# First attention stage of an eight-stage kernel: x loaded ahead of the context, scores ahead of values, heads ahead of gates

## The chip, the core and the metric

The kernel runs on one core of a Trainium2 chip. The core has TensorE (matmuls), VectorE, ScalarE, GpSimd and SyncE, each with its own instruction queue, and 16 transfer (DMA) engines that the queues of SyncE and ScalarE feed. The metric is the device time of one execution in microseconds (us), median of several runs.

## What is computed

Eight layers follow one another on x of shape (8, 128, 256): four attention layers and four feed-forward layers, each added to x after a layer norm. The change touches the first. All operands are 32-bit floats.

```python
# x: layer norm of x (8,128,256); k = v = ctx; 2 heads of width 128
Q, K, V = (einsum('bshd,hde->bshe', t, Wh) for t in (xh, kh, vh))
scores = einsum('bshe,bthe->bhst', Q, K) / sqrt(128)
masked = scores * Dn[None]                          # decay masks
A = maximum(abs(masked.sum(axis=0)), 1.0)           # summed over the batch
O = einsum('hst,bthe->bshe', A, V).reshape(b, s, dim)
Y = (O - mean(O)) / sqrt(var(O) + 1e-3) * gn_gamma + gn_beta
W = relu(x @ wg_w)
x = x_before + (W * Y) @ wo_w
```

The second layer is a feed-forward layer whose two weight matrices (w_fc, w_proj) are scaled by their largest magnitude and rounded to an 8-bit float grid. The first stage prepares that rounding while it computes the attention.

## The kernel before

The program is written out by hand, engine by engine. Each stage is a block in which every engine has a list of instructions, and semaphores say who waits for what; between stages all engines meet at a barrier. Nothing reorders the work: the order in the code is the order on the engine.

The first stage is `l0_attention`. x, context and results live in tiles of 128 partitions (positions) by 8 batches by 256. PS is the PSUM memory with eight banks, 128 x 512 each. A product of 32-bit floats takes two passes on TensorE, so an instruction in the code is two in the trace; a transpose is one.

TensorE's order before: turn the context (L299, 16 transposes), keys (L307, 4 matmuls), turn the normalised x (L313, 16), values (L320, 16 matmuls), queries (L327, 4), scores (L333, 16), two small steps for the scales of the weights (`spread_max`, L180 and L183), gates (L341, 16 matmuls), heads (L349, 4), 40 filler matmuls whose result nobody reads (`keep_busy`, L1095), turn the gated result Y (L358, 16), output matmuls (L366, 16).

ScalarE starts four kinds of loads in its queue (identity, x in two halves, decay masks, gate and norm weights), loads its function table, and then copies results out of PSUM: the turned context (L258), keys (L262), turned x (L266), queries (L270), gates with their relu (L274). Then it fills a large padded area for the third stage with zeros (L276), and copies the turned Y (L280).

VectorE runs the layer norm (`layer_norm`, L97: statistics L102, L105, L107 in two halves, then the scaling L111, with a power on GpSimd between, L120), copies the values (L378), finds the largest magnitude of w_fc and w_proj (L382, L384), masks the scores (L388 to L393), makes the scales (`make_scales`, L187), and rounds w_fc to the grid (`weights_to_grid`, five instructions over 128 x 2048: L397, L151 to L157). Then it waits for the heads, takes their statistics (L87), normalises and gates them (L407, L413, L418), rounds w_proj the same way and adds the output to x (L422).

SyncE's queue loads the context in two halves (L231) and Wh (L233), waits until x and the context have landed, and loads wo, w_fc and w_proj (L236 to L238). Then it clears two scratch areas in DRAM (L240, L242).

Of the kernel before, what the change touches and what calls it, by code (L numbers as in the profile page):

```python
# [12 lines left out]
ACT = mybir.ActivationFunctionType  # L13
AX = mybir.AxisListType

B, S, D = 8, 128, 256
P = 128
# [78 lines left out]

def layer_norm(nc, dve, steps, T, target, var_ready, rstd_ready, xn_ready):  # L97

    for half in range(2):
        some = slice(half * B // 2, (half + 1) * B // 2)  # L100
        for b in batches_of(half):
            steps.mark(nc.vector.bn_stats(T.bn[:, b, :], T.X[:, b, :]))  # L102
        steps.settle()
        for b in batches_of(half):
            steps.mark(nc.vector.bn_aggr(T.mv[:, b, :], T.bn[:, b, :]))  # L105
        steps.settle()
        nc.vector.tensor_scalar(T.vareps[:, some], T.mv[:, some, 1], LN_EPS, None, ALU.add).then_inc(var_ready, 1)  # L107
# [94 lines left out]
def l0_attention(nc, T, sem):  # L202
    ctx_in, x_in, ident_in, wh_in, dn_in = map(sem, ("l0a_ctx_in", "l0a_x_in", "l0a_ident_in", "l0a_wh_in", "l0a_dn_in"))
    slots_zeroed = sem("l0a_slots_zeroed")
# [21 lines left out]
    with nc.Block() as block:  # L226

        @block.sync
        def _(sp):
            for g in range(2):  # L230
                sp.dma_start(T.CTX[:, 4 * g:4 * g + 4, :],  # L231
                             T.dram["ctx"][4 * g:4 * g + 4].rearrange("b p d -> p b d")).then_inc(ctx_in, 16)
            sp.dma_start(T.Wh[:, :, :], T.dram["Wh"].rearrange("h d e -> d h e")).then_inc(wh_in, 16)  # L233
            sp.wait_ge(x_in, 32)
            sp.wait_ge(ctx_in, 32)
            sp.dma_start(T.wo[:, :, :], T.dram["wo"].rearrange("(c p) n -> p c n", c=DC)).then_inc(wo_in, 16)  # L236
            sp.dma_start(T.wfc[:, :, :], T.dram["wfcT"].rearrange("(c p) n -> p c n", c=DC)).then_inc(T.wfc_in, 16)
            sp.dma_start(T.wproj[:, :, :], T.dram["wprojT"].rearrange("(c p) n -> p c n", c=L0_FC)).then_inc(T.wproj_in, 16)  # L238

            sp.dma_start(T.slot_rows.rearrange("(t p) d -> p t d", p=P),  # L240
                         T.slot_zeros[:, 0:D].unsqueeze(1).to_broadcast([P, SLOT_TILES, D])).then_inc(slots_zeroed, 16)
            sp.dma_start(T.named_rows.rearrange("(t p) d -> p t d", p=P),  # L242
                         T.slot_zeros[:, 0:D + 1].unsqueeze(1).to_broadcast([P, SLOT_TILES, D + 1])).then_inc(slots_zeroed, 16)
            sp.wait_ge(slots_zeroed, 32)

        @block.scalar
        def _(act):
            act.dma_start(T.ident[:, :], T.dram["ident"]).then_inc(ident_in, 16)
            for g in range(2):
                act.dma_start(X[:, 4 * g:4 * g + 4, :],  # L250
                              T.dram["x"][4 * g:4 * g + 4].rearrange("b p d -> p b d")).then_inc(x_in, 16)
            act.dma_start(T.DnT[:, :, :], T.dram["dnT"].rearrange("h t s -> t h s")).then_inc(dn_in, 16)
# [41 lines left out]
        def _(pe):  # L294
            pe.wait_ge(ident_in, 16)
            pe.wait_ge(ctx_in, 32)
            for c in range(DC):
                for b in range(B):
                    t = nc.tensor.transpose(PS[:, 2 * c + b // 4, (b % 4) * P:(b % 4 + 1) * P],  # L299
                                            T.CTX[:, b, c * P:(c + 1) * P], T.ident[:, :])  # L300
# [8 lines left out]
            for c in range(DC):  # L309
                for b in range(B):  # L310
# [4 lines left out]
                    if b % 4 == 3:  # L315
                        t.then_inc(xn_turned, 1)
            pe.wait_ge(k_ready, 4)
            for h in range(L0_H):
                for b in range(B):
                    t = nc.tensor.matmul(PS[:, 2 * h + b // 4, (b % 4) * P:(b % 4 + 1) * P],  # L320
                                         T.CTXT[:, h, b * S:(b + 1) * S], T.Wh[:, h, :], start=True, stop=True)
                    if b % 4 == 3:
                        t.then_inc(v_mm, 1)
            for h in range(L0_H):
                for g in range(2):
                    pe.wait_ge(xnT_ready, 2 * h + g + 1)
                    nc.tensor.matmul(PS[:, 4 + 2 * h + g, :], T.Wh[:, h, :], T.XNT[:, h, g * HALF:(g + 1) * HALF],  # L327
                                     start=True, stop=True).then_inc(q_mm, 1)
            pe.wait_ge(v_ready, 4)
            for h in range(L0_H):  # L330
# [5 lines left out]
            spread_max(nc, pe, T, F, 1, 0, 2, 2, 3, amax_ready, amax_turned, scale_ready, scale_spread)  # L336
            pe.wait_ge(q_ready, 4)
            pe.wait_ge(wg_in, 16)
            for b in range(B):
# [3 lines left out]
                if b % 2:  # L343
                    t.then_inc(w_mm, 1)
            for h in range(L0_H):
                pe.wait_ge(a_ready, 2)
                pe.wait_ge(inv_ready, 1)
                for g in range(2):
                    nc.tensor.matmul(PS[:, 2 * h + g, :], AT[:, h, :],  # L349
                                     V[:, h, 4 * g:4 * g + 4, :].rearrange("p b e -> p (b e)"),  # L350
                                     start=True, stop=True).then_inc(o_mm, 1)
            pe.wait_ge(w_ready, 4)
            keep_busy(nc, T, 7, 40)
            for c in range(DC):
# [17 lines left out]
        def _(dve):  # L372
            steps = Steps(dve, step)
            dve.wait_ge(x_in, 32)
            layer_norm(nc, dve, steps, T, lambda b: T.XN[:, b, :], var_ready, rstd_ready, xn_ready)
            for k in range(4):
                dve.wait_ge(v_mm, k + 1)
                nc.vector.tensor_copy(V[:, k // 2, 4 * (k % 2):4 * (k % 2) + 4, :],  # L378
                                      PS[:, k, :].rearrange("p (b e) -> p b e", b=4)).then_inc(v_ready, 1)

            dve.wait_ge(T.wfc_in, 16)
            steps.mark(nc.vector.tensor_reduce(F.amax[:, 0:1], T.wfc[:, :, :], AX.XY, ALU.max, apply_absolute_value=True))  # L382
            dve.wait_ge(T.wproj_in, 16)
            nc.vector.tensor_reduce(F.amax[:, 1:2], T.wproj[:, :, :], AX.XY, ALU.max,  # L384
                                    apply_absolute_value=True).then_inc(amax_ready, 1)
# [2085 lines left out]
```

## Time and profile before

| | |
|---|---|
| time, median of 3 runs | 962.78 us (962.55 to 963.48) |
| the profiled execution's own time | 962.94 us |
| its span, first to last instruction | 961.1 us |
| mean granted TensorE clock over the span | 0.952 of full |
| first stage, from the first load to the last addition to x | 3.69 to 69.56 us |

TensorE is the busiest engine, VectorE comes second with 51%, ScalarE has 31%, GpSimd 22%. In the timeline a row is one group of equal instructions on one engine: its start, how long it took, the engine and line, and, in brackets, how long the engine had been idle before it and what ended that. Times are us from the start of the span. The granted clock is the share of TensorE's 2.4 GHz that the chip let through: 1.00 or 0.50.

### The profile page before, as it was taken

How to read it: one execution, taken by the hardware profiler on the slowest of the kernel's cores; microseconds unless marked ns; L12 is line 12 of the kernel's file. 1: busy time of each engine (PE TensorE's matmuls, PEld its weight loads, DVE VectorE, ACT ScalarE, POOL GpSimd, SP SyncE). 2: the span in 40 equal slices, each digit the busy share in tenths (PEclk: the TensorE clock that was granted, in tenths of full speed). 3: DMA queues.
4: the chain of work that ended last, by engine and by line, in shares of the span. 5: the costliest groups of instructions: out<-in, count | busy, mean ns of one | idle time of the engine just before them, and what ended most of it. 6: DMA issues, size and time to landing. Idle time of an engine off the chain costs nothing. (4 is left out here: it accounts for less than half of the span.)

```text
span 961.1 us, 15910 instructions
## 1 busy us (share of the span) xinstructions
PE 847.2 (88%) x6177; PEld 609.3 (63%) x6180; DVE 485.8 (51%) x1040; ACT 298.4 (31%) x475; POOL 215.5 (22%) x232
## 2 busy tenths in 40 slices
PE   5986767899999898998998999999998987898995
PEld 4764355444444676666886666666687555786764
DVE  3796786677873557335321222222226589642324
ACT  3424622245555135551110111211112332022330
POOL 1001000368888111000320000000060100243550
PEclk9999798699999999997999999999999989899998
DMA  8703116425200100006970011111020100542324
GB/s 263 210 3 106 49 50 171 101 52 146 53 3 2 56 1 1 3 3 245 393 289 6 28 38 40 33 38 40 22 85 30 40 2 2 165 131 77 109 91 137
DMA packets 63979, 79.65 MB, mean 83 GB/s; under 512 B 8787, under 2 KB 57155, under 8 KB 62627
## 3 DMA queue, kind: packets, MB, share of 16 engines
q1 hardware_dynamic: 58467, 67.55, 22.8%
q0 software_dynamic: 3408, 9.32, 2.8%
q10 hardware_dynamic: 2032, 1.77, 0.6%
q8 instruction: 51, 0.84, 0.4%
q14 instruction: 21, 0.17, 0.1%
HBM read 54.61 MB, written 23.61 MB: 81 GB/s over the span
## 5 line engine op out<-in xcount | busy, mean ns | idle before, releaser
L1769 PE MATMUL PS<-arena,XN 128*128 x368 | 135.7, 512 | 1.3 <-ACT XN L1842 1.3
L1721 PE MATMUL PS<-XNT,arena 128*128 128x256 f32 x448 | 105.3, 394 | 0.9 <-ACT CTX L1848 0.5
L1769 PEld LDWEIGHTS PS<-arena,XN 128*128 128x128 f32 x368 | 66.9, 192 | 53.0 <-issue 46.8
L1721 PEld LDWEIGHTS PS<-XNT,arena 128*128 128x128 f32 x448 | 88.3, 198 | 14.5 <-ACT arena L1848 0.9
L974 DVE TENSOR_REDUCE arena<-PS 128x2 f32<-128x512 f32 x128 | 81.9, 685 | 27.5 <-PE PS L832 27.2
L1978 DVE TENSOR_TENSOR CTX<-CTX,PS 128x640 f32<-128x640 f32 (+1 forms) x46 | 26.7, 579 | 128.3 <-ACT CTX L1856 128.3
L1095 PE MATMUL PS<-ident 128*128 128x128 f32 x570 | 74.7, 290 | 10.9 <-PEq L2427 10.9
L941 ACT ACTIVATE arena<-PS 128x1024 f32<-128x1024 f32 x64 | 65.2, 1024 | 60.6 <-PE PS L854 56.1
L1095 PEld LDWEIGHTS PS<-ident 128*128 128x128 f32 x570 | 72.0, 205 | 14.0 <-issue 13.5
L788 POOL TENSOR_TENSOR arena<-arena 128x1024 f32<-128x1024 f32 x32 | 75.1, 2355 | 24.6 <-PE PS L879 21.9
L1788 PE MATMUL PS<-arena,XN 128*128 x322 | 77.4, 380 | 1.6 <-DVE XN L1982 1.6
L1942 DVE TENSOR_TENSOR arena<-CTX,PS 128x256 f32<-128x256 f32 x56 | 23.6, 421 | 100.1 <-ACT CTX L1836 100.1
L120 POOL TENSOR_TENSOR rstd<-vareps,minus_half 128x4 f32<-128x4 f32 x16 | 18.1, 1132 | 238.6 <-DVE vareps L107 238.6
L1856 ACT ACTIVATE CTX<-PS 128x640 f32<-128x640 f32 (+1 forms) x46 | 23.5, 511 | 130.9 <-PE PS L1769 130.9
L1697 POOL DMA_INDIRECT arena<-slot_results,arena x16 | 15.2, 949 | 215.4 <-DMA slot_results<-CTX 210.8
L1788 PEld LDWEIGHTS PS<-arena,XN 128*128 128x128 f32 x322 | 57.7, 190 | 8.4 <-issue 2.1
L832 PE MATMUL PS<-arena 73*128 73x256 bf16 x256 | 47.4, 294 | 11.6 <-DMA arena<-scr_q 5.9
L1836 ACT ACTIVATE CTX<-PS 128x256 f32<-128x256 f32 x56 | 21.5, 384 | 115.5 <-PE PS L1721 115.4
L1735 PE MATMUL PS<-arena 128*128 128x256 f32 x224 | 51.4, 381 | 3.7 <-DVE arena L1942 3.7
L1982 DVE COPY XN<-PS 128x640 f32<-128x640 f32 (+1 forms) x46 | 28.7, 625 | 44.8 <-PE PS L1779 44.8
L1735 PEld LDWEIGHTS PS<-arena 128*128 128x128 f32 x224 | 42.2, 190 | 11.0 <-DVE arena L1942 5.3
L854 PE MATMUL PS<-arena 76*128 76x256 bf16 x256 | 41.5, 288 | 1.6 <-DMA arena<-arena 1.6
(305 smaller groups left out, 1317.2 us busy)
## 6 DMA issues: line engine op xcount, KB each, us to landing
arena<-in_l2f_gate_up SPq DMA_DIRECT2D x10, 1280.0 KB
arena<-in_l2f_down SPq DMA_DIRECT2D x10, 640.0 KB
scr_k<-arena SPq DMA_DIRECT2D x24, 192.0 KB, 2.6
arena<-scr_k SPq DMA_DIRECT2D x8, 576.0 KB
arena<-scr_q SPq DMA_DIRECT2D x24, 192.0 KB
arena<-in_l3f_gate_up SPq DMA_DIRECT2D x10, 352.0 KB
named_rows<-arena SPq DMA_DIRECT2D x1, 2955.5 KB, 26.9
arena<-named_rows SPq DMA_DIRECT2D x23, 128.5 KB, 2.1
```

Source lines behind the costliest of these rows:

```text
L788: nc.gpsimd.tensor_tensor(ES[:, q % 2, :, :], E[:, first, :, :], E[:, first + 1, :, :], ALU.add).then_inc(sum_ready, 1)
L832: t = nc.tensor.matmul(PS[:, n % 2, tc * POS:(tc + 1) * POS], QS[b % BUFS][0:MAX_ROW, k, tc * P:(tc + 1) * P], KS[b % BUFS][0:MAX_ROW, k, ...
L854: t = nc.tensor.matmul(PS[:, 2 + 2 * (n % 2) + j // 2, (j % 2) * POS:(j % 2 + 1) * POS], KS[b % BUFS][0:STACK_ALL, h, c * P:(c + 1) * P], ...
L941: nc.scalar.activation(E[:, n % 4, :, :].rearrange("p (a b) t -> p a (b t)", a=2), PS[:, 2 + 2 * (n % 2):4 + 2 * (n % 2), :], ACT.Exp, sca ...
L974: nc.vector.tensor_reduce(MX[:, b, PC * k:PC * k + PC], PS[:, (RING * (2 * b + k // HH) + k % HH) % 2, :].rearrange("p (c s) -> p c s", c=PC),
L1095: nc.tensor.matmul(T.PS[:, bank, 0:P], T.ident[:, :], T.ident[:, :], start=True, stop=True)
L1721: t = nc.tensor.matmul(PS[:, n % 4, half * QUARTER:(half + 1) * QUARTER], WSGU[p // 4][:, c, half * cols + starts[k]:half * cols + starts[ ...
L1735: t = nc.tensor.matmul(PS[:, 4 + p % 4, b * D:(b + 1) * D], HT[p % 2][:, k, b * S:(b + 1) * S], WSD[p // 4][:, k, :], start=(k == 0), stop ...
L1769: i = nc.tensor.matmul(GU[:, lo:hi], ROWST[:, t % 2, c, :], WGU[:, bass.ds(expert[t], 1), c, lo:hi], start=(c == 0), stop=(c == DC - 1))
L1788: i = nc.tensor.matmul(PS[:, 6 + t % 2, 0:D], GHT[:, t % 2, k, :], WD[:, bass.ds(expert[t], 1), k, :], start=(k == 0), stop=(k == chunks - 1))
L1978: nc.vector.tensor_tensor(GH[:, t % 2, :], GH[:, t % 2, :], GU[:, cols:2 * cols], ALU.mult).then_inc(gh_ready, 1)
L1982: nc.vector.tensor_copy(GHT[:, t % 2].rearrange("p k n -> p (k n)"), HT_PS[:, 0:chunks * P]).then_inc(ghT_ready, 1)
```

## The change

Loads: x goes first, its first half on SyncE's queue ahead of the context, its second half on ScalarE's queue. Each half of x and of the context has a semaphore of its own; the layer norm waits for a half at a time, and so does the turning of the context. ScalarE's queue waits for both halves of x before it issues its other loads. wo moves behind w_fc and w_proj.

TensorE: the values move from ahead of the queries to behind the scales, into PSUM banks 4 to 7, and the heads move ahead of the gates; 28 filler matmuls stand where 40 stood. ScalarE copies the values, VectorE no longer does. Between the two searches for the largest magnitude VectorE waits for the first to be done.

```diff
-def layer_norm(nc, dve, steps, T, target, var_ready, rstd_ready, xn_ready):
+def layer_norm(nc, dve, steps, T, target, var_ready, rstd_ready, xn_ready, arrived=None):
     for half in range(2):
         some = slice(half * B // 2, (half + 1) * B // 2)
+        if arrived:
+            dve.wait_ge(arrived[half], 16)
...
         def _(sp):
+            sp.dma_start(X[:, 0:4, :], T.dram["x"][0:4].rearrange("b p d -> p b d")).then_inc(x_in[0], 16)
             for g in range(2):
                 sp.dma_start(T.CTX[:, 4 * g:4 * g + 4, :],
-                             T.dram["ctx"][4 * g:4 * g + 4].rearrange("b p d -> p b d")).then_inc(ctx_in, 16)
+                             T.dram["ctx"][4 * g:4 * g + 4].rearrange("b p d -> p b d")).then_inc(ctx_in[g], 16)
...
-            sp.wait_ge(x_in, 32)
-            sp.wait_ge(ctx_in, 32)
+            for g in range(2):
+                sp.wait_ge(x_in[g], 16)
+                sp.wait_ge(ctx_in[g], 16)
...
         def _(act):
             act.dma_start(T.ident[:, :], T.dram["ident"]).then_inc(ident_in, 16)
+            act.dma_start(X[:, 4:8, :], T.dram["x"][4:8].rearrange("b p d -> p b d")).then_inc(x_in[1], 16)
             for g in range(2):
-                act.dma_start(X[:, 4 * g:4 * g + 4, :],
-                              T.dram["x"][4 * g:4 * g + 4].rearrange("b p d -> p b d")).then_inc(x_in, 16)
+                act.wait_ge(x_in[g], 16)
...
             for k in range(4):
+                act.wait_ge(v_mm, k + 1)
+                nc.scalar.activation(V[:, k // 2, 4 * (k % 2):4 * (k % 2) + 4, :],
+                                     PS[:, 4 + k, :].rearrange("p (b e) -> p b e", b=4), ACT.Copy).then_inc(v_ready, 1)
+            for k in range(4):
                 act.wait_ge(w_mm, k + 1)
...
             pe.wait_ge(ident_in, 16)
-            pe.wait_ge(ctx_in, 32)
             for c in range(DC):
                 for b in range(B):
+                    if c == 0 and b % 4 == 0:
+                        pe.wait_ge(ctx_in[b // 4], 16)
...
             for h in range(L0_H):
                 pe.wait_ge(a_ready, 2)
                 pe.wait_ge(inv_ready, 1)
+                pe.wait_ge(v_ready, 4)
...
             pe.wait_ge(w_ready, 4)
-            keep_busy(nc, T, 7, 40)
+            keep_busy(nc, T, 7, 28)
...
             dve.wait_ge(T.wproj_in, 16)
+            steps.settle()
```

TensorE's instructions from the turning of x to the filler, before (L313 turn x, L320 values, L327 queries, L333 scores, L180 and L183 scales, L341 gates, L349 heads, L1095 filler):

```order
L313 MATMUL PS<-ident,XN 128x128 x16
L320 MATMUL PS<-arena,CTXT 128x128 x16
L327 MATMUL PS<-XNT,arena 128x512 x4
L333 MATMUL PS<-arena 128x128 x16
L180 MATMUL PS<-ident,arena 1x128 x2
L183 MATMUL PS<-arena,ones 128x2
L341 MATMUL PS<-arena,XNT 128x256 x16
L349 MATMUL PS<-arena 128x512 x4
L1095 MATMUL PS<-ident 128x128 x40
```

The same stretch of TensorE now (L323 turn x, L330 queries, L336 scores, L182 and L185 scales, L343 values, L352 heads, L359 gates, L1102 filler):

```order
L323 MATMUL PS<-ident,XN 128x128 x16
L330 MATMUL PS<-XNT,arena 128x512 x4
L336 MATMUL PS<-arena 128x128 x16
L182 MATMUL PS<-ident,arena 1x128 x2
L185 MATMUL PS<-arena,ones 128x2
L343 MATMUL PS<-arena,CTXT 128x128 x16
L352 MATMUL PS<-arena 128x512 x4
L359 MATMUL PS<-arena,XNT 128x256 x16
L1102 MATMUL PS<-ident 128x128 x28
```

The values moved from ahead of the queries to behind the scales, and the gates from ahead of the heads to behind them.

ScalarE's queue at the start of the stage, before, up to the copies of the turned context:

```order
L248 DMA ident<-in_ident 128x128
L250 DMA X<-in_x 128x4x256 x2
L252 DMA arena<-in_dnT 128x2x128
L253 DMA arena<-in_wg 128x2x256
L254 DMA arena<-in_gn_gamma 128x256
L255 DMA arena<-in_gn_beta 128x256
L258 ACT_TABLE_LOAD
L258 ACTIVATE CTXT<-PS 128x512 [waits l0a_ctx_turned] x4
```

And now:

```order
L253 DMA ident<-in_ident 128x128
L254 DMA X<-in_x 128x4x256
L257 DMA arena<-in_dnT 128x2x128 [waits l0a_x_in1,l0a_x_in0]
L258 DMA arena<-in_wg 128x2x256
L259 DMA arena<-in_gn_gamma 128x256
L260 DMA arena<-in_gn_beta 128x256
L263 ACT_TABLE_LOAD
L263 ACTIVATE CTXT<-PS 128x512 [waits l0a_ctx_turned] x4
```

One half of x left this queue, and the four later loads, the table load and the copies now stand behind a wait for both halves.

## Rows read from the trace of the kernel before

**Rows 1.** Page, busy time of TensorE: us (share of the span) xinstructions.

```profile
PE 847.2 (88%) x6177; PEld 609.3 (63%) x6180; DVE 485.8 (51%) x1040; ACT 298.4 (31%) x475; POOL 215.5 (22%) x232
```

**Rows 2.** Timeline (start us, us, engine line): ScalarE's queue and its table load.

```profile
5.32 0.93 ACTq L252 DMA_DIRECT2D arena<-in_dnT  x1
...
7.99 1.28 ACT L258 ACT_TABLE_LOAD   x1 [7.99 <-issue]
```

**Rows 3.** Stretch 5.0 to 12.7: busy us by engine, granted clock, DMA share, GB/s.

```profile
5.00:12.70 7.70, 2.25 (x11) 2.28 (x12) 0.00 (x0) 2.15 (x3) 0.00 (x0) 1.00 1.01 326
```

**Rows 4.** Timeline of TensorE in the first stage.

```profile
10.45 3.65 PE L299 MATMUL PS<-ident,CTX 128*128 128x128 f32 x16 [10.45 <-DMA CTX<-in_ctx]
13.89 4.85 PE L307 MATMUL PS<-CTXT,arena 128*128 128x512 f32 x8
18.59 2.06 PE L313 MATMUL PS<-ident,XN 128*128 128x128 f32 x16
20.48 3.74 PE L320 MATMUL PS<-arena,CTXT 128*128 128x128 f32 x32
24.05 3.60 PE L327 MATMUL PS<-XNT,arena 128*128 128x512 f32 x8
27.49 3.73 PE L333 MATMUL PS<-arena 128*128 128x128 f32 x32
...
33.11 0.38 PE L183 MATMUL PS<-arena,ones 1*128 1x2 f32 x2 [1.67 <-DVE arena L193]
33.42 8.86 PE L341 MATMUL PS<-arena,XNT 128*128 128x256 f32 x32
42.12 3.60 PE L349 MATMUL PS<-arena 128*128 128x512 f32 x8
45.55 9.09 PE L1095 MATMUL PS<-ident 128*128 128x128 f32 x80
56.38 4.53 PE L358 MATMUL PS<-ident,arena 128*128 128x128 f32 x16 [1.74 <-DVE arena L418]
61.69 7.14 PE L366 MATMUL PS<-arena 128*128 128x256 f32 x32 [0.78 <-ACT arena L280]
```

**Rows 5.** Timeline of VectorE in the first stage.

```profile
12.70 1.40 DVE L102 BATCH_NORM_STATS2 bn<-X 128x6 f32<-128x256 f32 x4 [11.29 <-DMA X<-in_x]
...
16.55 2.83 DVE L111 TENSOR_SCALAR XN<-X,mv,rstd 128x256 f32<-128x256 f32 x8
...
27.06 2.27 DVE L384 TENSOR_REDUCE arena<-arena 128x1 f32<-128x2048 f32 x1
...
33.92 1.28 DVE L397 TENSOR_SCALAR arena<-arena 128x2048 f32<-128x2048 f32 x1
...
40.09 2.29 DVE L157 TENSOR_TENSOR arena<-arena 128x2048 bf16<-128x2048 f32 x1
45.82 2.75 DVE L87 BATCH_NORM_STATS2 bn<-PS 128x6 f32<-128x256 f32 x8 [3.43 <-PE PS L349]
...
67.08 2.48 DVE L422 TENSOR_TENSOR X<-X,PS 128x512 f32<-128x512 f32 x4
```

**Rows 6.** Timeline of ScalarE: copies of turned x, the fill, the last copy.

```profile
19.28 2.10 ACT L266 ACTIVATE XNT<-PS 128x512 f32<-128x512 f32 x4
...
42.81 7.90 ACT L276 ACTIVATE arena<-ones 128x9248 f32<-128x9248 f32 x1
...
60.95 0.60 ACT L280 ACTIVATE arena<-PS 128x512 f32<-128x512 f32 x1 [0.26 <-PE PS L358]
```

**Rows 7.** Two stretches: busy us by engine, granted clock, DMA share, GB/s.

```profile
33.50:36.80 3.30, 3.30 (x8) 2.68 (x9) 3.13 (x5) 0.00 (x0) 0.00 (x0) 0.50 1.08 266
...
57.40:60.70 3.30, 3.30 (x13) 2.50 (x13) 3.27 (x6) 1.79 (x3) 0.00 (x0) 0.50 0.00 0
```

**Rows 8.** Transfers of w_proj: count, KB, us from issue to landing.

```profile
arena<-in_wprojT SPq DMA_DIRECT2D x1, 1024.0 KB, 8.3
```

**Rows 9.** Groups by line and shape: VectorE's copies of the values.

```profile
L378 DVE COPY arena<-PS 128x512 f32<-128x512 f32 x4 | 2.8, 692 | 2.8 <-PE PS L320 2.8
```

More of the change, by code:

```diff
@@ L202, in l0_attention @@
 def l0_attention(nc, T, sem):
-    ctx_in, x_in, ident_in, wh_in, dn_in = map(sem, ("l0a_ctx_in", "l0a_x_in", "l0a_ident_in", "l0a_wh_in", "l0a_dn_in"))
+    ident_in, wh_in, dn_in = map(sem, ("l0a_ident_in", "l0a_wh_in", "l0a_dn_in"))
+    x_in, ctx_in = [sem("l0a_x_in0"), sem("l0a_x_in1")], [sem("l0a_ctx_in0"), sem("l0a_ctx_in1")]
     slots_zeroed = sem("l0a_slots_zeroed")
@@ L229, in _ @@
         def _(sp):
+            sp.dma_start(X[:, 0:4, :], T.dram["x"][0:4].rearrange("b p d -> p b d")).then_inc(x_in[0], 16)
             for g in range(2):
                 sp.dma_start(T.CTX[:, 4 * g:4 * g + 4, :],
-                             T.dram["ctx"][4 * g:4 * g + 4].rearrange("b p d -> p b d")).then_inc(ctx_in, 16)
+                             T.dram["ctx"][4 * g:4 * g + 4].rearrange("b p d -> p b d")).then_inc(ctx_in[g], 16)
             sp.dma_start(T.Wh[:, :, :], T.dram["Wh"].rearrange("h d e -> d h e")).then_inc(wh_in, 16)
-            sp.wait_ge(x_in, 32)
-            sp.wait_ge(ctx_in, 32)
-            sp.dma_start(T.wo[:, :, :], T.dram["wo"].rearrange("(c p) n -> p c n", c=DC)).then_inc(wo_in, 16)
+            for g in range(2):
+                sp.wait_ge(x_in[g], 16)
+                sp.wait_ge(ctx_in[g], 16)
             sp.dma_start(T.wfc[:, :, :], T.dram["wfcT"].rearrange("(c p) n -> p c n", c=DC)).then_inc(T.wfc_in, 16)
             sp.dma_start(T.wproj[:, :, :], T.dram["wprojT"].rearrange("(c p) n -> p c n", c=L0_FC)).then_inc(T.wproj_in, 16)
+            sp.dma_start(T.wo[:, :, :], T.dram["wo"].rearrange("(c p) n -> p c n", c=DC)).then_inc(wo_in, 16)
             sp.dma_start(T.slot_rows.rearrange("(t p) d -> p t d", p=P),
@@ L316, in _ @@
                         t.then_inc(xn_turned, 1)
[L317 to L323, printed above, removed]
             for h in range(L0_H):
@@ L328, in _ @@
                                      start=True, stop=True).then_inc(q_mm, 1)
-            pe.wait_ge(v_ready, 4)
+            pe.wait_ge(k_ready, 4)
             for h in range(L0_H):
@@ L337, in _ @@
             pe.wait_ge(q_ready, 4)
+            for h in range(L0_H):
+                for b in range(B):
+                    t = nc.tensor.matmul(PS[:, 4 + 2 * h + b // 4, (b % 4) * P:(b % 4 + 1) * P],
+                                         T.CTXT[:, h, b * S:(b + 1) * S], T.Wh[:, h, :], start=True, stop=True)
+                    if b % 4 == 3:
+                        t.then_inc(v_mm, 1)
+            for h in range(L0_H):
+                pe.wait_ge(a_ready, 2)
+                pe.wait_ge(inv_ready, 1)
+                pe.wait_ge(v_ready, 4)
+                for g in range(2):
+                    nc.tensor.matmul(PS[:, 2 * h + g, :], AT[:, h, :],
+                                     V[:, h, 4 * g:4 * g + 4, :].rearrange("p b e -> p (b e)"),
+                                     start=True, stop=True).then_inc(o_mm, 1)
+            pe.wait_ge(v_ready, 4)
             pe.wait_ge(wg_in, 16)
@@ L344, in _ @@
                     t.then_inc(w_mm, 1)
[L345 to L351, printed above, removed]
             pe.wait_ge(w_ready, 4)
-            keep_busy(nc, T, 7, 40)
+            keep_busy(nc, T, 7, 28)
             for c in range(DC):
@@ L373, in _ @@
             steps = Steps(dve, step)
[L374 to L379, printed above, removed]
+            layer_norm(nc, dve, steps, T, lambda b: T.XN[:, b, :], var_ready, rstd_ready, xn_ready, arrived=x_in)
             dve.wait_ge(T.wfc_in, 16)
```

## The prediction

> **What bounds the kernel now.** I read four views in this order: busy times, the timeline of the first stage engine by engine, the table of stretches with the granted clock, and the transfers. The busy times show TensorE at 88% of the span [rows 1], but that is an average over eight stages, and the change touches only the first. So the question is what ends last between 10 and 70 us. In TensorE's timeline [rows 4] the stage is one chain. It starts when the context lands (10.45). It turns the context, makes keys K, turns the normalised x, and makes values V from 20.48, queries Q from 24.05 and scores from 27.49. Then VectorE takes over: masks, scales, and the first conversion of weights to the 8-bit grid, 33.92 to 42.38 [rows 5]. VectorE then sits idle to 45.82, when the group statistics start: it waits for the last of the four matmuls with the values (heads), which TensorE starts only at 42.12, because the 32 gate passes stand ahead of them from 33.42 [rows 4, 5]. From 45.82 VectorE is busy without a break. TensorE turns its result from 56.38 and starts the output matmuls at 61.69; the last addition to x ends at 67.08 + 2.48 = 69.56 [rows 4, 5].
>
> The granted clock is the third thing to see. It is 0.50 from 33.5 to 36.8 and from 57.4 to 60.7, which is 1.2 GHz in place of 2.4 [rows 7]. Each stretch came after TensorE had sat idle, for 1.67 and 1.74 us; after the gap of 0.78 ahead of the output matmuls there was none [rows 4]. Its price: the 32 gate passes took 8.86 us and the 32 output passes of the same size 7.14, so one stretch costs 1.7 us.
>
> All sums are against the profiled execution: 962.94 us, span 961.1, so 1.8 lie outside the span and stay. The median of the runs is 962.78, 0.16 lower.
>
> **Loads.** Today context and x share the transfer engines; the context is complete at 10.45, x at 12.70 [rows 4, 5]. Afterwards x goes first. x, context and the identity are 2.16 MB; at the 326 GB/s that flowed from 5.0 to 12.7 [rows 3] the second context half lands 6.6 us after 5.0, at 11.6, if nothing else flows, and at 12.8 if the smaller loads that ScalarE issues behind x (up to 0.4 MB) all get ahead of it. Today all of it is in by 12.70. I take 12.1. The first half comes earlier, so four turns are done; twelve remain, at 3.65/16 = 0.228 each [rows 4]: 2.7 us, keys from 14.9 where they start at 13.89. The end of the keys moves by less. Eight key passes took 4.70 us (13.89 to 18.59), eight query passes 3.44, 0.43 each [rows 4]; the difference, 1.26, is 2.9 passes at half the clock, so the clock rose at about 16.4. If it rises then again, the keys end at 14.9 + 3.44 + 0.75 = 19.1. This part **costs 0.5 us** (0.2 to 0.8). VectorE gains over 3 us on its normalisation (12.70 to 19.38 today), but nobody waits for that: TensorE is then still at the keys.
>
> **ScalarE's queue.** It now waits for both halves of x (about 9.0 to 9.2) before its four other issues and its table load. From the first of these issues to the table load are 2.67 us, the load is 1.28 [rows 2]: free at 13.0 to 13.2, first copy done at 13.8. TensorE wants that copy at 14.9. Cost nothing, cover 1.1 us; the rival below is the case without it. Wh (0.13 MB) lands 0.4 us behind the context, also in time. On the SP queue the feed-forward weights go ahead of wo, which is wanted only at 61.69. The second of them took 8.3 us to land [rows 8]; issued near 12.7 it is there at 21, its reduction (2.27) [rows 5] done by 23.5, before the scores. Nothing gained, nothing lost.
>
> **Values out from under the scores.** Between turned x and queries stood the values: 24.05 − 20.48 = 3.57 us. Turning x now begins at 19.1 and takes 1.9 (18.59 to 20.48), queries begin near 21.0. Their input copies take 2.10 together on ScalarE [rows 6], follow the key copies, and stay ahead of the passes. Scores begin at 21.0 + 3.44 = 24.4, **3.1 us earlier**. VectorE is done with the maxima by then, so its conversion begins 33.92 − 27.49 = 6.43 us behind it, at 30.8, and ends at 39.3.
>
> **Values, heads, gates.** TensorE's next work begins 33.42 − 27.49 = 5.93 us behind the scores' start, at 30.3; the gap of 1.67 us is still there, because make_scales has not moved. I let the half clock follow it as today. Values: 3.57 + 1.7 = 5.2, to 35.5. The added wait is that of the heads for the last value copy on ScalarE: 0.26 to start, 0.60 to run, 0.14 back, as at 60.95 [rows 6] and 61.69. Behind it are queued the heads and the gates. Heads from 36.4; the statistics start 45.82 − 42.12 = 3.70 behind, at 40.1, against 45.82: 5.7 us for VectorE. At full clock the heads would be 1.7 earlier and VectorE's own 39.3 would bind, 6.5.
>
> By rows ScalarE is the right place for the copy: VectorE took 0.69 us for such a one [rows 9], ScalarE 0.60 [rows 6]. [...]
>
> **What takes part of it back.** The gates come after the heads now: 36.4 + 3.43 (42.12 to 45.55) + 6.83 (7.14 less its tail) = 46.65. ScalarE's fill of the padded tiles (7.90 us) started 0.69 behind the gates' end (42.12 to 42.81) [rows 4, 6], so it now runs 47.35 to 55.25. Until 50.71 today it hides; VectorE's result for the turns would now be there from 50.7 on, and ScalarE's copies of these turns queue behind the fill. TensorE's own filler matmuls (28 in place of 40: 28 × 9.09/40 = 6.4 us, 47.6 to 53.9) and the 16 turns (to 55.8) fit under the fill. The four copies then take 2.10: output matmuls at 55.25 + 2.10 + 0.14 = 57.5 against 61.69. **Net 4.2 us.** The tail, 61.69 to 69.56, is unchanged: VectorE's second conversion ends 5.7 earlier and stays under the output matmuls. The next stage starts from a barrier and shifts as a whole.
>
> Forecast: 962.94 − 4.2 = **958.7 us**. With the loads between 0.2 and 0.8 it is 958.4 to 959.0.
>
> **Rivals.** (a) The half clock behind the scores doesn't come: values, heads and gates 1.5 to 1.7 earlier, fill ends at 53.6, but the turns then bind the copies: output matmuls near 55.9, gain 5.8, **957.1**. For it: TensorE's work around that gap has shifted by 3 us. Against: the gap is as long as today. The Trainium skill would side with it ("TensorE: Matmul & The Clock Gate", Why this matters for your kernels: short gaps between bursts should not cost the clock); the trace disagrees, two gaps of 1.7 us were each followed by 0.50 [rows 4, 7].
> (b) The wait for the fill leaves TensorE idle from 55.8 to 57.5, 1.7 us, the length that cost the clock twice: output matmuls at 8.9, not 7.1, gain 2.5, **960.4**. Against: the gap of 0.78 cost nothing, and turns run up to it. (a) and (b) together give 958.8.
> (c) The clock rises later at the start, because TensorE now waits between the fourth and the fifth turn: all eight key passes at half, 14.9 + 6.9 = 21.8, 2.7 later, gain 1.5, **961.4**.
> (d) Later stages give the gain back: the mean granted clock of 0.952 over the span means some 90 us at half the clock, most of it there, and a shifted start can add one or two stretches of 1.7 on the chain: 961 to 962.5.
> (e) **Slower**: x lands no earlier than today, at 12.7, and ScalarE's queue is stuck behind it. First copy at 12.7 + 2.67 + 1.28 + 0.6 = 17.25; TensorE idles 2.4 us and makes the keys at half clock, 17.35 to 24.2, and turns x at half, 3.65, to 27.8. Queries then start 6.9 later than forecast: **965.6**. It decides from x landing after 10.3. Against: x is issued first, and 1.1 MB at 326 GB/s are 3.4 us.
>
> **How the numbers follow.** Forecast 0.40; (a) with or without (b) 0.16; (b) alone 0.18; (c) 0.11; (d) 0.09; (e) and other losses 0.06. About 0.2%, 1.9 us, is what a measurement of this kernel can tell from no change, so faster means below 960.9: the first three groups, 0.74. Within it: (c) and (d), 0.20. Slower 0.06. The range runs from 956.8, just under (a), to 961.5, over (c).
>
> **What would show it.** In the profile of the changed kernel: first turn near 10, keys from 14.9; first copy on ScalarE done before that; scores near 24.4; first conversion from 30.8; statistics at 40.1; fill from 47.4 to 55.3 with the copies right behind it; output matmuls at 57.5; next stage 4.2 us earlier. Wrong would be: a key pass waiting for ScalarE, statistics that wait for heads past 41, output matmuls at 0.50, or a first stage that ends as forecast and a span that doesn't follow.

## The result, and the profile after

The changed kernel took 956.41 us (median of 20 executions, 949.3 to 965.0), the kernel before 962.01 us (954.9 to 970.2, 20 executions beside them). The ratio is 0.9937, interval 0.9913 to 0.9961: 3.8 to 8.4 us faster, where 4.2 were forecast, and 0.4 us below the range. Two later comparisons of the same two kernels gave 0.9967 (0.9940 to 0.9994) and 0.9966 (0.9939 to 0.9993). Over all executions with a listed clock the means are 962.7 ± 0.3 (146 of before) and 957.7 ± 0.6 us (44 of the changed kernel): 5.0 us. Without the 13 of them that lie more than 1.5% above the fastest of their kernel they are 962.1 and 957.3, 4.8 us apart. Executions of one kernel spread over 16 (the changed kernel) to 22 us (before); what goes with that is shown below.

The profiled execution took 961.3 us, span 959.3, against 962.94 and 961.1: its span is only 1.8 us shorter. So this pair understates the gain, and it must be read for where time goes, not for how much. The timeline of TensorE in the changed kernel (start, length, engine, line, count, idle before):

```profile
10.60 1.08 PE L309 MATMUL PS<-ident,CTX 128*128 128x128 f32 x4 [10.60 <-DMA CTX<-in_ctx]
12.74 2.82 PE L309 MATMUL PS<-ident,CTX 128*128 128x128 f32 x12 [1.05 <-DMA CTX<-in_ctx]
16.12 5.80 PE L317 MATMUL PS<-CTXT,arena 128*128 128x512 f32 x8 [0.56 <-ACT CTXT L263]
21.77 1.91 PE L323 MATMUL PS<-ident,XN 128*128 128x128 f32 x16
23.51 3.60 PE L330 MATMUL PS<-XNT,arena 128*128 128x512 f32 x8
26.95 3.73 PE L336 MATMUL PS<-arena 128*128 128x128 f32 x32
...
32.57 0.38 PE L185 MATMUL PS<-arena,ones 1*128 1x2 f32 x2 [1.67 <-DVE arena L195]
32.88 5.46 PE L343 MATMUL PS<-arena,CTXT 128*128 128x128 f32 x32
39.12 3.67 PE L352 MATMUL PS<-arena 128*128 128x512 f32 x8 [0.78 <-ACT arena L279]
42.63 7.07 PE L359 MATMUL PS<-arena,XNT 128*128 128x256 f32 x32
50.39 6.52 PE L1102 MATMUL PS<-ident 128*128 128x128 f32 x56 [0.69 <-ACT arena L283]
56.74 1.91 PE L369 MATMUL PS<-ident,arena 128*128 128x128 f32 x16
60.24 7.14 PE L377 MATMUL PS<-arena 128*128 128x256 f32 x32 [1.58 <-ACT arena L289]
```

Against [rows 4]: keys start at 16.12, not 13.89, and wait for ScalarE (0.56). Scores start at 26.95 against 27.49, 0.5 us earlier and not 3.1. The heads (39.12) now precede the gates (42.63), and the output matmuls start at 60.24 against 61.69. The other engines in the same stage, against [rows 2, 5, 6]:

```profile
12.10 1.41 DVE L104 BATCH_NORM_STATS2 bn<-X 128x6 f32<-128x256 f32 x4 [1.79 <-DMA X<-in_x]
12.16 0.37 ACTq L257 DMA_DIRECT2D arena<-in_dnT  x1
...
14.09 1.28 ACT L263 ACT_TABLE_LOAD   x1 [14.09 <-issue]
...
15.38 2.06 ACT L263 ACTIVATE CTXT<-PS 128x512 f32<-128x512 f32 x4
...
42.90 2.75 DVE L87 BATCH_NORM_STATS2 bn<-PS 128x6 f32<-128x256 f32 x8 [1.05 <-PE PS L352]
...
50.23 7.91 ACT L285 ACTIVATE arena<-ones 128x9248 f32<-128x9248 f32 x1
...
58.04 2.05 ACT L289 ACTIVATE arena<-PS 128x512 f32<-128x512 f32 x4
```

The second half of x landed only at 12.10, and ScalarE's queue stood still until then: decay masks at 12.16, table load at 14.09, first copy at 15.38. Statistics start at 42.90 against 45.82. The fill ends at 50.23 + 7.91 = 58.14, and the copies of the turned result follow it at once.

Granted clock of the changed kernel (the number behind the five engines' busy times), behind the scores, under the fillers, at the output matmuls:

```profile
33.50:36.70 3.20, 3.20 (x20) 3.20 (x20) 3.13 (x3) 1.19 (x2) 0.00 (x0) 0.59 1.11 296
50.40:56.90 6.50, 6.50 (x58) 6.50 (x59) 6.46 (x16) 6.50 (x1) 0.00 (x0) 1.00 0.01 3
60.30:67.30 7.00, 7.00 (x32) 5.90 (x32) 5.78 (x5) 0.00 (x0) 0.00 (x0) 1.00 0.00 0
```

One stretch at half the clock in the first stage, where before had two [rows 7]. A second profile of the changed kernel had none (span 954.2):

```profile
31.08 3.84 PE L343 MATMUL PS<-arena,CTXT 128*128 128x128 f32 x32
35.70 3.67 PE L352 MATMUL PS<-arena 128*128 128x512 f32 x8 [0.78 <-ACT arena L279]
...
40.08 2.75 DVE L87 BATCH_NORM_STATS2 bn<-PS 128x6 f32<-128x256 f32 x8
```

The values took 3.84 in place of 5.46 us behind the same gap of 1.67, the heads were done early, and VectorE went from its conversion to the statistics without idling.

### The profile page after: what moved, and what is told of

It reads as the page before. It is cut to its first block and busy times, and to the rows that moved or that the text cites. A ratio compares the mean times of both kernels' runs of the same rounds, so it can differ in the third digit from the quotient of the medians.

```text
span 959.3 us, 15868 instructions
## 1 busy us (share of the span) xinstructions
PE 847.3 (88%) x6156; PEld 606.3 (63%) x6156; DVE 483.5 (50%) x1036; ACT 299.7 (31%) x479; POOL 215.5 (22%) x232
## 3 DMA queue, kind: packets, MB, share of 16 engines
q1 hardware_dynamic: 58995, 68.08, 22.7%
## 5 line engine op out<-in xcount | busy, mean ns | idle before, releaser
L1102 PE MATMUL PS<-ident 128*128 128x128 f32 x546 | 72.1, 290 | 11.6 <-PEq L2434 10.9
L795 POOL TENSOR_TENSOR arena<-arena 128x1024 f32<-128x1024 f32 x32 | 75.1, 2353 | 29.9 <-PE PS L886 27.6
L1102 PEld LDWEIGHTS PS<-ident 128*128 128x128 f32 x546 | 69.4, 206 | 14.7 <-issue 13.0
L1863 ACT ACTIVATE CTX<-PS 128x640 f32<-128x640 f32 (+1 forms) x46 | 23.5, 510 | 129.2 <-PE PS L1776 129.2
L839 PE MATMUL PS<-arena 73*128 73x256 bf16 x256 | 49.6, 304 | 10.2 <-DMA arena<-scr_q 5.2
L876 PE MATMUL PS<-arena 128*32 128x256 f32 x512 | 44.4, 421 | 0.1
```

Of the source, the lines that this page charges most:

```text
L795: nc.gpsimd.tensor_tensor(ES[:, q % 2, :, :], E[:, first, :, :], E[:, first + 1, :, :], ALU.add).then_inc(sum_ready, 1)
L839: t = nc.tensor.matmul(PS[:, n % 2, tc * POS:(tc + 1) * POS], QS[b % BUFS][0:MAX_ROW, k, tc * P:(tc + 1) * P], KS[b % BUFS][0:MAX_ROW, k, ...
L876: t = nc.tensor.matmul(PS[32 * j:32 * j + 32, 6 + b % 2, 0:POS], VZ[b * PC + c][:, g * P + 32 * j:g * P + 32 * j + 32], E[:, n % 4, j, :], ...
L1102: nc.tensor.matmul(T.PS[:, bank, 0:P], T.ident[:, :], T.ident[:, :], start=True, stop=True)
```

## The experiments

The moments of the first stage, us from the span's start, one profile per row:

| kernel | keys | scores | statistics | output matmuls | last addition ends |
|---|---|---|---|---|---|
| before | 13.9 | 27.5 | 45.8 | 61.7 | 69.6 |
| before, again | 13.8 | 27.6 | 44.2 | 60.1 | 68.0 |
| changed | 16.1 | 27.0 | 42.9 | 60.2 | 68.1 |
| changed, 2nd | 16.2 | 25.2 | 40.1 | 56.8 | 64.7 |
| changed, 3rd | 16.1 | 26.2 | 42.1 | 59.4 | 67.3 |
| loads alone | 16.1 | 29.4 | 46.0 | 61.8 | 71.7 |
| order alone | 12.9 | 22.6 | 38.6 | 55.9 | 63.8 |
| order alone, 2nd | 12.9 | 22.7 | 37.7 | 54.4 | 62.3 |
| heads ahead, alone | 13.9 | 27.7 | 42.6 | 59.0 | 66.9 |
| values behind, alone | 12.9 | 23.2 | 46.0 | 61.7 | 69.7 |

Times spread with the clock. Each execution lists its span and mean granted clock, and 2 x (1 − clock) x span is its time at half the clock: 81 to 112 us in the profiles, 70 to 132 us over all executions. Within kernels, over 340 executions, one us more of it goes with 0.32 us more time (correlation 0.89). The last column takes the mean to 95 us at half, by that slope; the error there is that of the mean. "At equal clock" below means this column. Means are over all executions of a kernel. The three groups of runs of the changed kernel give 958.8, 959.8 and 959.2 in that column, so what differs by less than a us between two kernels is weakly supported.

| kernel | executions | mean us | us at half | mean at 95 us at half |
|---|---|---|---|---|
| before | 146 | 962.7 ± 0.3 | 98.0 | 961.8 ± 0.1 |
| changed | 44 | 957.7 ± 0.6 | 90.4 | 959.2 ± 0.2 |
| loads alone | 12 | 962.8 ± 0.8 | 96.3 | 962.4 ± 0.5 |
| order alone | 18 | 955.0 ± 0.9 | 91.1 | 956.3 ± 0.4 |
| heads ahead, alone | 12 | 960.0 ± 0.5 | 96.3 | 959.5 ± 0.6 |
| values behind, alone | 12 | 962.3 ± 1.2 | 98.8 | 961.1 ± 0.5 |
| changed, no wait for x on ScalarE | 12 | 957.5 ± 1.0 | 93.5 | 958.0 ± 0.3 |
| changed, x on SyncE's queue | 12 | 956.4 ± 1.1 | 89.7 | 958.1 ± 0.5 |
| changed, fill in two | 12 | 956.6 ± 1.4 | 91.1 | 957.8 ± 0.5 |
| order alone, fill in two | 12 | 956.0 ± 1.2 | 95.8 | 955.7 ± 0.5 |
| before, gaps filled | 12 | 962.7 ± 1.2 | 94.2 | 962.9 ± 0.6 |
| changed, gaps filled | 12 | 955.8 ± 1.0 | 87.0 | 958.3 ± 0.4 |
| order alone, gaps filled | 12 | 954.9 ± 0.9 | 90.2 | 956.4 ± 0.4 |
| order alone, fill in two, gaps filled | 12 | 953.3 ± 1.0 | 89.8 | 955.0 ± 0.6 |

**Both kernels again.** No edit.

> The kernel before, unchanged, with its own profile beside the others. Theory Q (what the first pair of profiles shows is the whole effect: the first stage ends 1.4 us earlier): first stage ends at 69.6 again, ratio 1.000. Theory C (the stretches of TensorE at half the clock fall differently from execution to execution, in all stages, and that spreads the times by several us): the same instructions, but another mean granted clock and a span that differs from 961.1 by up to 5 us with the stretches.

> The changed kernel, unchanged, with another profile. Theory Q: last addition to x in the first stage ends at 68.1 as in the first profile, ratio 0.998. Theory C: the first stage ends between 64.5 and 68.5 depending on where the half clock falls, and the ratio is nearer to 0.994.

> The changed kernel once more, beside the version with the loads of before. First stage ends between 64.6 and 68.1 as in the two profiles, by where the half clock falls; ratio to before 0.994 to 0.997.

Before: ratio 0.9988 (0.9966 to 1.0010), first stage ends at 68.0, not 69.6, because its gates ran at full clock (7.17 us in place of 8.86). Changed: its first stage ended at 68.1, 64.7 and 67.3 in the three profiles. Theory Q falls by the ends of the stage, theory C holds: with the same instructions the stage moves by 1.6 us in before and by 3.4 in the changed kernel. The ratio 0.9967 lies between what the two theories expected.

**Loads alone, order alone.** The change cut in two. The first is the kernel before with only the edits of the two load queues and of the waits for x and the context:

```diff
+            sp.dma_start(X[:, 0:4, :], T.dram["x"][0:4].rearrange("b p d -> p b d")).then_inc(x_in[0], 16)
...
+            act.dma_start(X[:, 4:8, :], T.dram["x"][4:8].rearrange("b p d -> p b d")).then_inc(x_in[1], 16)
             for g in range(2):
-                act.dma_start(X[:, 4 * g:4 * g + 4, :],
-                              T.dram["x"][4 * g:4 * g + 4].rearrange("b p d -> p b d")).then_inc(x_in, 16)
+                act.wait_ge(x_in[g], 16)
```

The second is the changed kernel with its loads as before, but the waits by halves:

```diff
-            sp.dma_start(X[:, 0:4, :], T.dram["x"][0:4].rearrange("b p d -> p b d")).then_inc(x_in[0], 16)
...
+            sp.dma_start(T.wo[:, :, :], T.dram["wo"].rearrange("(c p) n -> p c n", c=DC)).then_inc(wo_in, 16)
...
-            sp.dma_start(T.wo[:, :, :], T.dram["wo"].rearrange("(c p) n -> p c n", c=DC)).then_inc(wo_in, 16)
...
-            act.dma_start(X[:, 4:8, :], T.dram["x"][4:8].rearrange("b p d -> p b d")).then_inc(x_in[1], 16)
             for g in range(2):
-                act.wait_ge(x_in[g], 16)
+                act.dma_start(X[:, 4 * g:4 * g + 4, :],
+                              T.dram["x"][4 * g:4 * g + 4].rearrange("b p d -> p b d")).then_inc(x_in[g], 16)
```

> The kernel before with the changed loads alone (x first, ScalarE's queue waiting for x, context waited for by halves, wo behind the feed-forward weights). Theory A (ScalarE's queue is late: its wait for x holds the four loads and the table load, first copy of the turned context at 15.4 in place of 11.6): keys start at 16.1, queries about 3.0 us later than before, first stage ends near 72.5, ratio 1.003. Theory B (the late loads are hidden by the slow clock at the start): the first stage ends within 0.7 us of 69.6, ratio 1.000.

> The changed kernel with the loads of before: only scores ahead of values, heads ahead of gates, values copied by ScalarE, 28 filler matmuls. Theory A: scores start near 24.0, statistics near 39.8, fill from 47 to 55, first stage ends near 65.0, ratio 0.995, about 3 us faster than the whole change. Theory B: as the whole change, within 0.7 us.

> The changed kernel with the loads of before, once more. Theory A (the loads cost the changed kernel 1 to 3 us): ratio 0.992 to 0.994, 2 to 3 us below the changed kernel of this call. Theory B (its first result was luck of the clock): no difference from it, within 1 us.

Order alone: ratios 0.9909 (0.9874 to 0.9944) and 0.9940 (0.9912 to 0.9969). Its second profile has the first half of the context at 8.11 and the keys from 12.92:

```profile
8.00 1.28 ACT L262 ACT_TABLE_LOAD   x1 [8.00 <-issue]
8.11 1.09 PE L308 MATMUL PS<-ident,CTX 128*128 128x128 f32 x4 [8.11 <-DMA CTX<-in_ctx]
...
12.92 4.41 PE L316 MATMUL PS<-CTXT,arena 128*128 128x512 f32 x8
```

At equal clock it is 2.9 ± 0.5 us faster than the whole change, as theory A expected: in the new order the loads cost time. In the old order they gave 0.9989 (0.9961 to 1.0018), and 0.6 ± 0.5 us slower at equal clock, less than theory A's 0.3%. Their queries came 1.8 us later than in the second profile of before. The first stage of that profile ended 2.1 to 3.7 us later than in the two of before, but there 6.8 us at half clock (59.2 to 66.0) lay over the output matmuls, which took 9.19 us in place of 7.14, behind a gap of only 0.78. Why the old order hides more of the loads is not settled.

**What of the loads costs.** Two versions of the changed kernel. One drops ScalarE's wait for x:

```diff
-            for g in range(2):
-                act.wait_ge(x_in[g], 16)
```

The other issues both halves of x on SyncE's queue, and keeps the wait:

```diff
-            sp.dma_start(X[:, 0:4, :], T.dram["x"][0:4].rearrange("b p d -> p b d")).then_inc(x_in[0], 16)
+            for g in range(2):
+                sp.dma_start(X[:, 4 * g:4 * g + 4, :],
+                             T.dram["x"][4 * g:4 * g + 4].rearrange("b p d -> p b d")).then_inc(x_in[g], 16)
...
-            act.dma_start(X[:, 4:8, :], T.dram["x"][4:8].rearrange("b p d -> p b d")).then_inc(x_in[1], 16)
```

> The changed kernel without ScalarE's wait for x: decay masks, gate and norm weights are issued at once and the table load comes at about 7.5 in place of 14.1. Theory W (the wait holds the table load, and that holds the keys): the first copy follows the first turns, keys start within 0.3 us of the end of the turns. If the context then still lands at 12.8, keys start near 15.7 in place of 16.2, 0.5 us gained. Theory S (the loads behind the wait share the transfer engines with the context): the 0.65 MB land ahead of part of the context, which comes 1 to 2 us later, turns end near 17, and the keys start 0.5 to 1.2 us later than in the changed kernel. Ratio to before 0.996 to 0.998 under either.

> The changed kernel with both halves of x on SyncE's queue, ahead of the context; ScalarE still waits for them. Theory H (the second half of x was late because ScalarE's queue starts later and then shares the engines with the context): x lands whole near 9.6, the table load comes near 12.3 in place of 14.1, the context is complete at about 12.8 as in the changed kernel, turns end near 15.6 and the keys start there, 0.5 us earlier than in the changed kernel. Theory R (the transfer engines are simply slower than the prediction's 326 GB/s): x lands after 11, the table load after 13.5, keys at 16.

Without the wait:

```profile
7.71 1.28 ACT L261 ACT_TABLE_LOAD   x1 [7.71 <-issue]
...
13.28 2.82 PE L307 MATMUL PS<-ident,CTX 128*128 128x128 f32 x12 [1.40 <-DMA CTX<-in_ctx]
...
15.89 4.48 PE L315 MATMUL PS<-CTXT,arena 128*128 128x512 f32 x8
```

The table load is 6.4 us earlier, but the context is complete 0.5 us later (13.28 against 12.74), and the keys gain 0.2. Both theories were half right: behind the wait TensorE idled 0.56, 0.50 and 0.44 us ahead of the keys in the three profiles of the changed kernel, and without it the context comes about as much later. At equal clock this version is 1.2 ± 0.4 us faster than the changed kernel, more than the keys gain; where the rest comes from is not shown. With x on SyncE's queue:

```profile
9.55 0.39 ACTq L258 DMA_DIRECT2D arena<-in_dnT  x1
...
9.93 1.40 DVE L104 BATCH_NORM_STATS2 bn<-X 128x6 f32<-128x256 f32 x4
...
11.49 1.28 ACT L264 ACT_TABLE_LOAD   x1 [11.49 <-issue]
...
12.52 2.82 PE L310 MATMUL PS<-ident,CTX 128*128 128x128 f32 x12 [0.30 <-DMA CTX<-in_ctx]
...
15.13 4.58 PE L318 MATMUL PS<-CTXT,arena 128*128 128x512 f32 x8
```

ScalarE's first issue behind the wait came at 9.55 in place of 12.16, keys 1.0 us earlier: theory H. At equal clock it is 1.1 ± 0.5 us faster. In the changed kernel the bytes by queue (q1 is SyncE's, q10 ScalarE's) from 4 to 8.3 and from 8.3 to 10.6 were

```profile
q1 hardware_dynamic: 807, 0.81, 61.2%
q10 hardware_dynamic: 175, 0.10, 9.5%
```

```profile
q1 hardware_dynamic: 421, 0.41, 55.1%
q10 hardware_dynamic: 406, 0.41, 54.9%
```

ScalarE's queue moved 0.10 of 0.91 MB at first, then half, while SyncE's queue was already at the context. The half of x on it had to share with the context it was meant to precede. Of the 0.10 MB, 64 KB are the identity, which is ahead of x in that queue. From 7 to 8 us it moved almost nothing:

```profile
q1 hardware_dynamic: 382, 0.37, 106.1%
q10 hardware_dynamic: 12, 0.01, 1.8%
```

Whether that comes from the place behind the identity or from the way two queues share is not separated: no run loads x ahead of the identity. What remains, 2.2 us between 15.13 and 12.92, is x ahead of the context as such.

**Which part of the order gains.** Before with the block of the gates, as it stands, put behind that of the heads, and nothing else:

```diff
-            pe.wait_ge(wg_in, 16)
-            for b in range(B):
...
             for h in range(L0_H):
                 pe.wait_ge(a_ready, 2)
...
+            pe.wait_ge(wg_in, 16)
+            for b in range(B):
...
```

And order alone with the gates back ahead of the heads (values still behind the scores, copied by ScalarE, and the context still waited for by halves) and 40 fillers:

```diff
-            for h in range(L0_H):
-                pe.wait_ge(a_ready, 2)
...
+            for h in range(L0_H):
+                pe.wait_ge(a_ready, 2)
...
-            keep_busy(nc, T, 7, 28)
+            keep_busy(nc, T, 7, 40)
```

> The kernel before with one edit: the heads stand ahead of the gates. Values, loads, VectorE's copies and 40 filler matmuls as before. Theory G (the gain of the change comes from the gates leaving the path to the statistics, and what is left binds on VectorE's conversion): heads run from about 33.4 to 37, statistics start where VectorE's conversion ends, 42.4, against 45.8 and 44.2 in the two profiles of before; first stage ends near 66.2 with the clock up, ratio 0.997. Theory V (moving the values brings the gain): statistics stay at 44 or later, ratio 1.000.

> Loads as before, values behind the scores and copied by ScalarE, but the gates ahead of the heads and 40 filler matmuls, as before. Theory G: TensorE has the same work ahead of the statistics as before plus the wait for the last value copy (0.8 us), so statistics start between 43.5 and 46 (less with the clock up), first stage ends within 1 us of before, ratio 0.999 to 1.002. Theory V: scores 3.5 us earlier bring the statistics 3 us earlier, ratio 0.996.

Heads ahead: ratio 0.9979 (0.9960 to 0.9997), 2.2 ± 0.6 us at equal clock. Values behind the scores, alone: 0.9980 (0.9946 to 1.0013), 0.7 ± 0.5 us. Statistics in the first, then in the second:

```profile
42.58 2.75 DVE L87 BATCH_NORM_STATS2 bn<-PS 128x6 f32<-128x256 f32 x8
```

```profile
42.27 3.60 PE L359 MATMUL PS<-arena 128*128 128x512 f32 x8
...
45.98 2.75 DVE L87 BATCH_NORM_STATS2 bn<-PS 128x6 f32<-128x256 f32 x8 [7.90 <-PE PS L359]
```

Theory G holds. In the first VectorE goes straight from the conversion to the statistics. In the second the scores come 4 us earlier than in before and VectorE merely idles 7.90 us for the heads. Together, in order alone, they gave 5.5 ± 0.4 (961.8 to 956.3), more than their sum of 2.9 ± 0.8: earlier scores pay once the gates are out of the way.

**The fill.** Eleven of the seventeen padded tiles are zeroed ahead of the value copies, six where the fill stood, with 14 fillers:

```diff
+            nc.scalar.activation(T.padded[:, 0:FILLED], T.ones[:, 0:1].to_broadcast([P, FILLED]), ACT.Copy,
+                                 scale=0.0).then_inc(T.padded_zeroed, 1)
             for k in range(4):
                 act.wait_ge(v_mm, k + 1)
...
-            nc.scalar.activation(T.padded, T.ones[:, 0:1].to_broadcast([P, (2 * B + 1) * 4 * (P + L2_HD)]), ACT.Copy,
+            nc.scalar.activation(T.padded[:, FILLED:], T.ones[:, 0:1].to_broadcast([P, PADDED_SIZE - FILLED]), ACT.Copy,
```

> The changed kernel with the fill of the padded tiles cut in two: eleven of seventeen tiles ahead of the value copies, where ScalarE idles for 6.3 us, six where the fill stood, and 14 filler matmuls in place of 28. Theory F (the fill, behind the gates, holds the copies of the turned result): the fill's second part ends near 50 in place of 54.7 (in a profile with the clock up), copies follow the turns, output matmuls start 5.0 us behind the first turned batch, 1.3 to 1.7 us earlier than in the changed kernel; ratio to before 0.9945. Theory N (VectorE's second conversion or the clock takes the place of the fill): less than 0.5 us.

> The loads of before, the changed order, and the fill cut in two with 14 filler matmuls. If the parts add up: 1 us below the changed order alone (what the split gave on the changed kernel's first stage), first stage ends between 61.5 and 63, ratio 0.990 to 0.992. If the second conversion on VectorE binds instead, the first stage ends where the conversion plus 2.5 us ends, 23.7 us behind the start of the statistics, whatever the fill does.

On the changed kernel:

```profile
46.81 2.92 ACT L291 ACTIVATE arena<-ones 128x3264 f32<-128x3264 f32 x1
...
55.08 7.14 PE L383 MATMUL PS<-arena 128*128 128x256 f32 x32 [0.88 <-ACT arena L295]
...
59.02 2.29 DVE L159 TENSOR_TENSOR arena<-arena 128x2048 bf16<-128x2048 f32 x1
61.35 2.48 DVE L435 TENSOR_TENSOR X<-X,PS 128x512 f32<-128x512 f32 x4
```

Output matmuls at 55.08 against 56.81 (2nd profile, scores at the same 25.15): 1.7 us, theory F. But the stage ended only 0.85 earlier, at 63.83: VectorE's second conversion ends at 61.31 and now binds, as theory N has it. Ratio 0.9929 (0.9896 to 0.9963), and 1.3 ± 0.6 us faster than the changed kernel at equal clock. On the order alone 0.9941 (0.9907 to 0.9974), stage end 61.4, 23.7 us behind the statistics at 37.7; over the executions the split brings 0.5 ± 0.6 there, which is within its error.

**The gaps.** Six fillers behind the transposes for the scales, and more around the turns (46 in place of 40 in before, six behind the turns in the changed kernel and in order alone; three with the fill in two). The first six stand behind a wait for the copies of the queries:

```diff
     t.then_inc(amax_turned, 1)
+    keep_busy(nc, T, 7, fill)
     pe.wait_ge(scale_ready, k)
```

> The kernel before with 12 more filler matmuls in the two gaps of TensorE that preceded half clock: 6 behind the transposes for the scales, 46 in place of 40 ahead of the turns. Theory K (half of the changed kernel's gain is that fewer stretches at half the clock fall on its first stage): no half clock in the first stage of this profile, statistics near 44.2, first stage ends at 66.5 to 67, and over the runs 2 to 3 us less than before, ratio 0.997 to 0.998. Theory L (the half clock of the first stage lies beside VectorE's work): ratio 0.9995 to 1.000.

> The changed kernel with 6 fillers behind the transposes for the scales and 6 behind the turns, ahead of the output matmuls. Theory K: its first stage had a half stretch in two of three profiles, now none; values always take 3.8 us, statistics at 40.1 to 40.9, first stage ends at 64.7 to 65.5; over the runs 1 us less than the changed kernel, ratio 0.994 to 0.995. Theory L: no difference.

> The same fillers on the changed order with the loads of before. Theory K: first stage ends at 62.3 always (63.8 and 62.3 in its two profiles), ratio near 0.992. Theory L: as without fillers, 0.991 to 0.994.

> Loads of before, changed order, fill cut in two, 14 filler matmuls ahead of the turns and 6 and 3 in the two gaps: all that helped. Theory K: first stage ends at 61.4, ratio 0.990 to 0.992, the fastest of all. If the filler matmuls delay the turns: output matmuls after 53.5.

Before with filled gaps: no half clock up to 68 us, and yet 1.0018 (0.9986 to 1.0051): theory K falls. Its stage ended at 68.1 because VectorE's chain, 23.7 us from statistics to last addition, binds there. Its profiled execution was a long one, 969.3 us, and spent more time at half later on. Here is its stretch from 130 to 240 us, and below it that of the changed kernel's 2nd profile (granted clock 0.80 and 0.89; the first profile of before has 0.89 too):

```profile
130.00:240.00 110.00, 89.91 (x662) 51.79 (x661) 72.10 (x134) 30.64 (x40) 37.60 (x39) 0.80 0.36 92
```

```profile
130.00:240.00 110.00, 94.43 (x805) 55.27 (x803) 79.49 (x151) 39.73 (x51) 50.66 (x51) 0.89 0.41 103
```

These are 44 and 24 us at half; all the profiles lie between. That stretch is far from the change, and the profiles differ by 20 us at half in it, by 31 over the whole span. The other three kernels with filled gaps had no half clock in their first stage, which ended at 64.2, 62.3 and 61.2, and gave the ratios 0.9947 (0.9916 to 0.9979), 0.9944 (0.9916 to 0.9973) and 0.9924 (0.9891 to 0.9957). At equal clock filled gaps gave 0.8 ± 0.4 us on the changed kernel and nothing on order alone (0.1 ± 0.5 slower). The last kernel, with all that helped, has the lowest mean of all, 953.3 us, 4.3 ± 1.2 below the changed kernel.

## Why the prediction was right or wrong

**What bounds the stage: right.** Gates ahead of the heads held the statistics, and VectorE's conversion binds behind them; heads ahead, alone, shows both.

**Loads: wrong, and this step failed.** It put x whole at 9.0 to 9.2, the first copy at 13.8 and the keys at 14.9, 0.5 us of cost. Measured were 12.1, 16.0 and 16.1; queries began at 23.5, 21.7 and 22.7 where 21.0 stood, and at equal clock the loads cost 2.9 ± 0.5 us. The sum divided bytes by the rate of all queues together; it had no term for what each of the two queues moves. Half of the 1.2 us at the keys is the context (12.74, not 12.1), half is ScalarE, which the prediction had put at no cost with 1.1 us to spare and which TensorE waited for by 0.56. The row for the opposite case was there: in before too, x on ScalarE's queue was 2.25 us behind the context on SyncE's [rows 4, 5]. Rival (e) named the right wait. It put its price too high, as it took x at 12.7 and 2.67 us from the first issue to the table load (1.93 measured, 12.16 to 14.09), and its chance too low. Also missed: waiting for the context by halves, which the order alone turns into keys at 12.9, a us earlier than in before.

**Scores 3.1 us earlier: wrong size**, 0.5, 2.3 and 1.3, by the loads and by when the clock rose in the keys (5.80, 3.92 and 5.02 us for the same eight passes). That this is the clock is read from the passes, 0.86 us each at first and 0.43 later; the granted clock in the views shows 1.00 throughout this part. Rival (c), that the clock rises later, so came in part: the keys were over at 21.8, 20.0 and 21.0, where (c) had 21.8 and the forecast 19.1. With the loads of before the scores are 4.9 and 4.8 us earlier.

**Values, heads: right.** 5.46 us at half clock (5.2 forecast), a wait of 0.78 for the last copy (0.9), statistics 3.8 behind the heads' start (3.7). Rival (a), the full clock there, came in one of three profiles of the changed kernel, and in five of nine over all with this order and this gap. ScalarE's copies took 0.60 us, as by the rows.

**The fill takes part back: right.** 50.23 to 58.14 and copies at once; the wait of the output matmuls was 1.58 (1.7 forecast). Freeing it brought 1.7 us there and 0.85 at the stage's end, since the second conversion is next.

**Rival (b), half clock at the output matmuls: did not come**, in any of seven profiles with a gap of 1.57 to 1.60 there.

**The total: 4.2 forecast, 5.0 ± 0.7 over all executions.** That they nearly agree is luck: two errors work against each other. At equal clock the change brought 2.6 ± 0.3, which is 1.6 less than forecast: the loads cost 2.9 where 0.5 stood, and the order, with the context waited for by halves, brought 5.5 where the forecast had 4.7 for the order itself. The rest, 7.6 us less at half clock times 0.32 = 2.4 us, had no term; rival (d) let the clock of later stages only take away. Up to 85 us of the span the two profiles of before have 10.2 and 6.8 us at half, those of the changed kernel 3.4, 0 and 3.4, which is most of the 7.6; but before, gaps filled, had 3.4 there and gained nothing. Over all executions the nine kernels with both moves on TensorE had 90.8 ± 0.9 us at half (146 executions), the five others 97.6 ± 0.7 (194). So the lower time at half goes with the new order or with its fewer fillers, which all nine also have, and not with the loads (loads alone 96.3, order alone 91.1). By which mechanism stays open. The range, 956.8 to 961.5, was cut from one execution's sum and left out how far the clock moves a few executions: the medians of the changed kernel were 956.4, 957.3 and 958.0 us in its three groups of runs.

## What to carry to other kernels

When a load is moved ahead of another, work out its landing by queue, with the share that each queue had in the trace, and list what its issuing engine holds behind the wait: issues, a table load, copies. Work that nobody awaits yet (here the gates) belongs behind the work that the busiest chain awaits. Here the earlier scores paid only after that. Where the granted clock varies between executions, compare many of them at equal time at half clock before naming a cause for one or two us.

## What the runs showed of the hardware

The length of a gap on TensorE did not decide alone what came behind it. The same gap of 1.67 us was followed by half clock in four of nine profiles with the new order, and in seven of all fourteen that have it; one of 1.74 ahead of the turns in four of four; one of 1.57 to 1.60 ahead of the output matmuls in none of seven; and in the loads alone the output matmuls ran at half behind 0.78 us. The Trainium skill ("TensorE: Matmul & The Clock Gate", The HAM clock gate) says that the point at which the clock rises is not the same in every run; the traces agree, 5.80, 3.92 and 5.02 us for the same keys. Time at half goes with 0.32 us of an execution for each us of it, and executions of one kernel lie up to 22 us apart. And two queues that issue at the same moment did not move alike: 0.81 MB against 0.10 from 4 to 8.3 us, even shares from there to 10.6.
